# The last feed-forward layer computed with tokens as rows instead of transposed

### What is the reference?

```python
def tlin(x, w, s):
    return jnp.einsum('bsi,oi->bso', x, w) * s
def ffn(x):                               # x: tokens x 128
    h = silu(tlin(x, w1, s1)) * tlin(x, w2, s2)    # 512 features
    h = gelu(tlin(h, h1, sh1))
    h = gelu(tlin(h, h2, sh2))
    return tlin(h, w3, s3)                # 128 features
x = x + layernorm(attention(layernorm(x)))
x = x + layernorm(ffn(layernorm(x)))
```

### Which lines change?

The last layer takes the activations as stationary (a tile of 128 tokens) and moves the 128 columns of w3's block, so that the result has tokens on partitions. For each tile there are four blocks of features, each with a high and a low part. The step projects all of v first and then runs the layer tile by tile. VectorE multiplies the bank by the scales, which are now broadcast over all partitions, into z_tok, and takes the statistics from there. ScalarE no longer takes part and nothing of z is transposed. In the step without a following chunk, products of three feature blocks for three tiles go ahead into three banks, and the rest follows in the tail. The scales come by one more small DMA.

```diff
-        z_t = sb("z_t", [P, CHUNK])
+        z_tok = sb("z_tok", [P, TILES, DIM])
+        s3_wide = sb("s3_wide", [P, DIM])
         z_hat = sb("z_hat", [P, TILES, DIM])
-        z_tok = x_norm
         y_out = sb("y_out", [P, TILES, DIM])
...
-            def last_layer(f, blocks, with_lo, part=WHOLE):
+            def last_product(f, k, t, b, with_lo):
+
+                w = slice(W3 + k * DIM, W3 + (k + 1) * DIM)
+                ps = bank[b][:, cols(t)]
+                hi, lo = g2_hi[:, k, cols(t)], g2_lo[:, k, cols(t)]
+                if with_lo:
+                    pe.matmul(ps, hi, ffn_lo[:, w], start=(k == 0), stop=False)
+                pe.matmul(ps, hi, ffn_hi[:, w], start=(k == 0 and not with_lo), stop=False)
+                return pe.matmul(ps, lo, ffn_hi[:, w], start=False, stop=(k == KF - 1))
+
+            def last_layer(f, with_lo, part=WHOLE):
                 s, tiles, b0 = part
-                for k in blocks:
-                    pe.wait_ge(g2_hi_set, KF * f + k + 1)
-                    pe.wait_ge(g2_lo_set, KF * f + k + 1)
-                    last = weigh(bank[b0 + B_LAST][:, s], W3 + k * DIM, g2_hi[:, k, s], g2_lo[:, k, s],
-                                 k == 0, k == KF - 1, with_lo)
-                if KF - 1 in blocks:
-                    last.then_inc(w3_ps, 1)
-
-            def turn_z(f, tiles, to_bank):
-                pe.wait_ge(z_set, f + 1)
-                for t in tiles:
-                    last = pe.transpose(bank[to_bank][:, cols(t)], z_t[:, cols(t)], ident[:, :])
-                last.then_inc(z_tok_ps, 1)
+                for n, t in enumerate(tiles):
+                    for k in range(KF):
+                        if n == 0:
+                            pe.wait_ge(g2_hi_set, KF * f + k + 1)
+                            pe.wait_ge(g2_lo_set, KF * f + k + 1)
+                        last = last_product(f, k, t, b0 + B_LAST, with_lo)
+                last.then_inc(w3_ps, 1)
 
...
                     second_hidden_layer(f, with_lo, WHOLE, [KF - 1])
+                    if not ahead:
+                        for k in range(KF - 1):
+                            pe.wait_ge(g2_hi_set, KF * f + k + 1)
+                            pe.wait_ge(g2_lo_set, KF * f + k + 1)
+                            last_product(f, k, 0, 0, with_lo)
+                        for t in range(1, TILES - 1):
+                            for k in range(KF - 1):
+                                last_product(f, k, t, t, with_lo)
                     if ahead:
                         project_qk(i + 1)
-                    last_layer(f, range(KF - 1), with_lo)
-                    if ahead:
-                        project_v(i + 1, range(TILES // 2))
-                        last_layer(f, [KF - 1], with_lo)
-                        project_v(i + 1, range(TILES // 2, TILES))
+                        for n in range(2):
+                            pe.wait_ge(g2_hi_set, KF * f + B_V[n] + 1)
+                            project_v(i + 1, range(2 * n, 2 * n + 2))
+                        last_layer(f, with_lo)
                         pe.wait_ge(qk_set, i + 2)
-                        turn_z(f, range(TILES), B_TOK)
                         similarities(i + 1)
                         linear_scores(i + 1)
                         project_gate(i + 1, [1])
...
-                last_layer(CHUNKS - 2, [KF - 1], with_lo)
+                pe.wait_ge(g2_hi_set, KF * (CHUNKS - 1))
+                pe.wait_ge(g2_lo_set, KF * (CHUNKS - 1))
+                for t in range(TILES - 1):
+                    last_product(CHUNKS - 2, KF - 1, t, t, with_lo)
+                for k in range(KF):
+                    last = last_product(CHUNKS - 2, k, TILES - 1, 0, with_lo)
+                last.then_inc(w3_ps, 1)
                 gated_layer(fa, with_lo, a, range(KF // 2, KF))
-                turn_z(CHUNKS - 2, range(TILES), B_LAST_Z)
-                gated_layer(fb, with_lo, b, range(1))
-                pe.wait_ge(z_copied, 1)
-                gated_layer(fb, with_lo, b, range(1, 2))
+                pe.wait_ge(z_tok_set, CHUNKS - 1)
+                gated_layer(fb, with_lo, b, range(2))
                 first_hidden_layer(fa, with_lo, a, range(KF // 2))
                 gated_layer(fb, with_lo, b, range(2, KF))
                 first_hidden_layer(fa, with_lo, a, range(KF // 2, KF))
                 first_hidden_layer(fb, with_lo, b)
                 second_hidden_layer(fa, with_lo, a)
                 second_hidden_layer(fb, with_lo, b)
-                last_layer(fa, range(KF), with_lo, a)
-                last_layer(fb, range(KF), with_lo, b)
-                for f, (s, tiles, b0) in HALVES:
-                    turn_z(f, tiles, b0 + B_Z)
+                last_layer(fa, with_lo, a)
+                last_layer(fb, with_lo, b)
 
...
-            def scale_z(f, part=WHOLE):
-                s, tiles, b0 = part
-                act.wait_ge(w3_ps, f + 1)
-                act.mul(z_t[:, s], bank[b0 + B_LAST][:, s], col(C_S3)).then_inc(z_set, 1)
...
-                    scale_z(i - 1)
...
-            def z_statistics(f, b=B_TOK, tiles=range(TILES)):
-                dve.wait_ge(z_tok_ps, f + 1)
-                statistics("ffn", f, of_bank(b), tiles)
-
-            def z_normalize(f, b=B_TOK, tiles=range(TILES)):
+            def scale_z(f, part=WHOLE):
+                s, tiles, b0 = part
+                dve.wait_ge(w3_ps, f + 1)
+                a, b = tiles[0], tiles[-1] + 1
+                dve.tensor_tensor(z_tok[:, a:b, :],
+                                  bank[b0 + B_LAST][:, s].rearrange("p (t d) -> p t d", d=DIM),
+                                  s3_wide[:, :].unsqueeze(1).broadcast_to([P, b - a, DIM]),
+                                  ALU.mult).then_inc(z_tok_set, 1)
+
+            def scale_z_of_banks(f):
+
+                dve.wait_ge(w3_ps, f + 1)
+                for b, tiles in ((0, slice(0, TILES, TILES - 1)), (1, slice(1, 2)), (2, slice(2, 3))):
+                    z = z_tok[:, tiles, :]
+                    last = dve.tensor_tensor(z, bank[b][:, :].rearrange("p (t d) -> p t d", d=DIM)[:, tiles, :],
+                                             s3_wide[:, :].unsqueeze(1).broadcast_to([P, z.shape[1], DIM]),
+                                             ALU.mult)
+                last.then_inc(z_tok_set, 1)
+
+            def z_statistics(f, tiles=range(TILES)):
+                dve.wait_ge(z_tok_set, f + 1)
+                statistics("ffn", f, of(z_tok), tiles)
+
+            def z_normalize(f, tiles=range(TILES)):
                 dve.wait_ge(rstd_done["ffn"], f + 1)
-                normalize("ffn", z_hat, of_bank(b), z_hat_set, tiles=tiles)
+                normalize("ffn", z_hat, of(z_tok), z_hat_set, tiles=tiles)
...
                     quadratic_heads(i + 1)
+                    scale_z(f)
                     z_statistics(f)
                     bias_similarities(i + 1)
...
+            for f, part in HALVES:
+                scale_z(f, part)
+                z_statistics(f, part[1])
             for f, (s, tiles, b0) in HALVES:
-                z_statistics(f, b0 + B_Z, tiles)
-            for f, (s, tiles, b0) in HALVES:
-                z_normalize(f, b0 + B_Z, tiles)
+                z_normalize(f, tiles)
 
                 dve.wait_ge(z_hat_set, f + 1)
```

More of the change, by code:

```diff
@@ L58 @@
 C_LNG, C_LNB, C_BG, C_BQK, C_GAMMA, C_BETA = 0, 1, 2, 4, 5, 9
-C_S1, C_S2, C_SH1, C_SH2, C_S3 = 13, 17, 21, 25, 29
-VEC_COLS = 30
+C_S1, C_S2, C_SH1, C_SH2 = 13, 17, 21, 25
+VEC_COLS = 29
 QUAD_Q, LIN_Q, QUAD_K, LIN_K = range(4)
@@ L75, with build @@
 AX_X = mybir.AxisListType.X
-def build(nc, x, att_w, ffn_w, vectors, bias_v, b_out, rel_emb, one_hot, own_keys, identity, out):
+def build(nc, x, att_w, ffn_w, vectors, bias_v, b_out, w3_scale, rel_emb, one_hot, own_keys, identity, out):
     ctx = ExitStack()
@@ L178, in build @@
         bank = [ctx.enter_context(nc.psum_tensor(f"bank{b}", [P, CHUNK], F32)) for b in range(8)]
-        B_LAST, B_V, B_GATE, B_SIM, B_TURN, B_TURN1, B_TOK = 0, (1, 2), (4, 5), 5, 6, 0, 7
+        B_LAST, B_V, B_GATE, B_SIM, B_TURN, B_TURN1, B_TOK = 0, (1, 2), (4, 5), 5, 6, 7, 7
         B_SAME, B_OTHER = 6, 3
@@ L183, in build @@
         B_SAME0 = 0
-        B_LAST_Z, B_Z = 3, 1
         vec_in, att_in, x_loaded, res_loaded = sem("vec_in"), sem("att_in"), sem("x_loaded"), sem("res_loaded")
         rel_in, ident_in, bout_in, bias_in = sem("rel_in"), sem("ident_in"), sem("bout_in"), sem("bias_in")
+        s3_in = sem("s3_in")
         ffn_in = [sem(f"ffn_in{p}") for p in range(len(FFN_PIECES))]
@@ L227, in build @@
         h2_ps, g2_hi_set, g2_lo_set = sem("h2_ps"), sem("g2_hi_set"), sem("g2_lo_set")
-        w3_ps, z_set, z_tok_ps, z_copied, z_hat_set, out_ready = (
-            sem("w3_ps"), sem("z_set"), sem("z_tok_ps"), sem("z_copied"), sem("z_hat_set"), sem("out_ready"))
+        w3_ps, z_tok_set, z_hat_set, out_ready = (
+            sem("w3_ps"), sem("z_tok_set"), sem("z_hat_set"), sem("out_ready"))
```

(23 more changed lines are left out.)

### What did one profiled run look like?

The page is one execution under the profiler, slowest core; times in us unless marked ns, Lnnn a source line. Parts: engine busy times, 40 slices in busy tenths (PEclk is TensorE's granted clock), DMA queues, the critical chain, the costliest instruction groups (busy, mean ns, idle before and its releaser), DMA issues.

```text
span 312.1 us, 5003 instructions
## 1 busy us (share of the span) xinstructions
PE 288.0 (92%) x1560; PEld 242.7 (78%) x1560; DVE 246.5 (79%) x685; ACT 179.5 (58%) x292; POOL 131.0 (42%) x159
## 2 busy tenths in 40 slices
PE   7857964999999999999999999999999999999992
PEld 4646942888988888888988898888888898777991
DVE  4897886698688868996889868886899687766864
ACT  2635460565745583468556574558346855657991
POOL 1693754423473325523571346332551355112612
PEclk9995989899999999999999999999999999999998
DMA  6900002001020001101020102000110002000011
GB/s 154 379 0 3 0 2 69 0 1 36 2 67 0 25 9 38 30 0 34 0 67 0 34 0 67 0 7 27 38 29 0 0 0 67 0 2 0 3 34 34
DMA packets 13999, 9.81 MB, mean 31 GB/s; under 512 B 898, under 2 KB 13060, under 8 KB 13988
## 3 DMA queue, kind: packets, MB, share of 16 engines
q1 hardware_dynamic: 13600, 9.45, 9.9%
q10 hardware_dynamic: 388, 0.22, 0.4%
HBM read 7.57 MB, written 2.10 MB: 31 GB/s over the span
## 4 chain that ended last, share of the span: by engine, by line
PE 81%; DVE 8%; issue 4%; ACT 2%; DMA 2%; POOL 2%; SPq 1%; DVEq 0%; POOLq 0%; ACTq 0%
PE bank L399 26%; PE bank L402 25%; PE bank L375 8%; PE bank L385 5%; DMA x_in<-in_x 2%; PE bank L358 2%; PE bank L349 2%; PE bank L362 2%; DVE x_hat L751 2%; PE bank L464 1%; PE bank L393 1%; PE bank L326 1%; PE bank L328 1%; PE bank L327 1%; PE bank L329 1%
## 5 line engine op out<-in xcount | busy, mean ns | idle before, releaser
L648 ACT ACTIVATE gelu_t<-bank,vec 128x512 f32<-128x512 f32 (+1 forms) x72 | 47.2, 656 | 52.1 <-PE bank L402 51.7
L399 PE MATMUL bank<-h_hi,ffn_hi 128*128 128x512 f32 (+1 forms) x180 | 66.1, 376 | 0.0
L402 PE MATMUL bank<-h_lo,ffn_hi 128*128 128x512 f32 (+1 forms) x180 | 65.0, 370 | 0.0
L399 PE MATMUL bank<-g_hi,ffn_hi 128*128 128x512 f32 (+1 forms) x144 | 52.1, 371 | 0.0
L402 PE MATMUL bank<-g_lo,ffn_hi 128*128 128x512 f32 (+1 forms) x144 | 51.7, 369 | 0.0
L640 ACT ACTIVATE silu_h<-bank,vec 128x512 f32<-128x512 f32 (+1 forms) x36 | 23.0, 641 | 32.8 <-PE bank L402 32.8
L399 PEld LDWEIGHTS bank<-h_hi,ffn_hi 128*128 128x128 f32 x180 | 33.8, 188 | 6.3 <-issue 1.0
L402 PEld LDWEIGHTS bank<-h_lo,ffn_hi 128*128 128x128 f32 x180 | 33.8, 188 | 5.3
L880 DVE TENSOR_TENSOR h_lo<-gelu_t,h_hi 128x512 fp32r<-128x512 f32 (+1 forms) x36 | 26.7, 759 | 12.9 <-ACT h_hi L650 12.8
L1094 POOL TENSOR_SCALAR h_hi<-silu_h 128x512 fp32r<-128x512 f32 (+1 forms) x36 | 26.5, 736 | 24.5 <-DVE silu_h L860 24.5
L375 PE MATMUL bank<-weights,v_tok 128*128 128x256 f32 x128 | 32.3, 411 | 3.0 <-DVE weights L813 3.0
(11 more groups left out here) (129 smaller groups left out, 602.5 us busy)
## 6 DMA issues: line engine op xcount, KB each, us to landing
ffn<-in_ffn_w SPq DMA_DIRECT2D x5, 512.0 KB, 8.3
x_res<-in_x SPq DMA_DIRECT2D x8, 256.0 KB, 3.0
x_in<-in_x SPq DMA_DIRECT2D x7, 256.0 KB, 2.8
out_x<-y_out SPq DMA_DIRECT2D x7, 256.0 KB, 2.4
att<-in_att_w SPq DMA_DIRECT2D x1, 320.0 KB, 4.5
ffn<-in_ffn_w SPq DMA_DIRECT2D x1, 256.0 KB, 9.0
out_x<-y_out SPq DMA_DIRECT2D x2, 128.0 KB, 1.8
hot<-in_one_hot ACTq DMA_DIRECT2D x1, 128.0 KB, 3.3
```

What stands on the lines that cost most here:

```text
L399: pe.matmul(ps, ffn_hi[:, w], hi, start=start, stop=False)
L402: return pe.matmul(ps, ffn_hi[:, w], lo, start=False, stop=stop)
L648: act.activation(gelu_t[:, m, s], bank[b0 + m][:, s], ACT.Gelu, scale=col(scale + m))
```

### What were the times without the change?

| | |
|---|---|
| median of the timed runs | 312.88 us |
| profiled execution, its own time | 314.17 us |
| its span in the profile | 312.1 us |
| mean granted TensorE clock | 0.975 |
| PE busy | 288.0 us, 92% |
| DVE busy | 246.5 us, 79% |
| ACT busy | 179.5 us, 58% |
| POOL busy | 131.0 us, 42% |
| PE's share of the chain that ended last | 81% |

### What happened to the run time?

The edit cost 4.4% of the run time.

The changed kernel takes 326.62 us (median of 4 runs, 325.85 to 327.46) against 313.19 us before in the same comparison (311.96 to 313.56): a ratio of 1.0437, 95% interval 1.0397 to 1.0477. It is slower by 13.4 us.

What follows compares the result with a forecast made beforehand. The prediction took TensorE to bound the kernel: 312.9 us + 36 (narrow products) + 2 (VectorE's delay) - 0.5 (tail) = about 350 us, range 312 to 353 us.

Steps and rivals of the forecast that it cites:

- That TensorE's own time decides: Whole kernel: TensorE bounds it, on 81% of the chain that ended last, nearly without a gap in the loop.
- That a narrow fp32r product costs what an f32 product of the same shape costs, 0.214 us: Last layer's 32 products: 6.85 us in all, 4.5 us more per chunk, 36 us over eight chunks; chance 0.5.
- The rival that narrow products keep the wide rate and end near 313 us: Last layer: 0.058 us for 128 columns, about 1.9 to 2.3 us; VectorE's delay takes back TensorE's gain; chance 0.35.
- The rival at 0.117 us, by the weight loads, ending near 325 us: Last layer: loading weights holds each product near the transposes' price; layer 3.8 us, 1.4 us more per chunk; chance 0.15.
- VectorE's delay, put at 0.3 us a step: Loop: VectorE's added scale delays statistics and attention weights; about 0.3 us for each of six steps, 2 us.
- The 3.0 us that mix was said to wait for the attention weights: Mix: it already waits 3.0 us in all for VectorE's operations ending in the attention weights, which the scale precedes.
- The tail, put at 0.5 us less: Kernel's tail: loses the hop over ScalarE and gives about 0.5 us back.

### Why was the prediction wrong?

**The main cause.** The last layer's 32 products of 128 moving columns start 0.111 us apart, because each waits for the load of its own 128 stationary columns; the moving columns alone would need 0.058 us. They take 3.52 us per chunk where eight wide products and four transposes took 2.33 us, 1.19 us more and 9.5 us over eight chunks, the largest part of the 13.4. With 64 stationary columns instead of 128, still moving all 128, they start 0.060 us apart and the kernel is back at the time of before (ratio 1.0005); with 64 moving columns instead of 128 they still start 0.11 us apart and nothing is gained (ratio 1.0446). The kernel before, with its weights stationary and its last layer cut into such narrow products, has the same distance and took 330.67 us against 315.01; about 3.1 us of that is a wait for the last block of the activations that this form added. The Trainium skill, page "TensorE: Matmul & The Clock Gate", section "LDWEIGHTS (loading the stationary operand)", puts a load at its number of columns divided by 1.2, in ns: an estimate of 107 ns for 128 columns, and the trace agrees with 111 at a granted clock of 1.00.

**That TensorE's own time decides: right.** It bounds the loop, and of the 1.68 us by which a step grew (33.86 to 35.54 us), 1.19 are its products, net of the transposes.

**That a narrow fp32r product costs what an f32 product of the same shape costs, 0.214 us: wrong, and this is the step that failed.** It gave 4.5 us more per chunk and 350 us. The row of the attention's output projection that it came from holds sixteen instructions in 1.71 us, 0.107 us each, and an f32 product is two of them. The fp32r product is one instruction, with one load of 128 stationary columns, and costs 0.111 us. The row had the right price, per instruction, and it was doubled. Instead of 36 us for eight chunks TensorE's own work grew by 9.5 us (1.19 times eight).

**The rival that narrow products keep the wide rate and end near 313 us: half right.** They stream at that rate, as 0.060 us with 64 stationary columns shows, but streaming is not what they wait for. With 64 stationary columns its account holds: the kernel took 315.00 us against 315.01. **The rival at 0.117 us, by the weight loads, ending near 325 us: right**, though it was given only 0.15; the measured 326.6 us lies in the range, far from its likeliest value. That the time came so close is in part luck: its 1.4 us more per chunk measured 1.19, and the 2.3 us ahead of the loop, which no price of the product explains, filled the gap.

**VectorE's delay, put at 0.3 us a step: right in mechanism, too small, and from a misread row.** The scale, 0.69 us long, stands between the end of the layer and the similarities' reading. TensorE's two waits behind it grew by 0.44 us, and without the scale in the loop a step took 35.07 instead of 35.54 us: 0.47 us a step. Most of it, 0.32 us, is ahead of the second gate product, which the prediction didn't name, and 0.12 ahead of mix. The 3.0 us that mix was said to wait for the attention weights are no wait of the loop: they are one wait, in the start-up, and in the loop of the kernel before mix followed the transposes at once (0.43 us after them). TensorE's timeline before:

```profile
43.01 5.38 PE L375 MATMUL bank<-weights,v_tok 128*128 128x256 f32 x16 [3.04 <-DVE weights L813]
```

**The tail, put at 0.5 us less: too small.** From the start of the last mix to that of the last layer's last product the time grew by 2.3 us (49.7 to 52.0), as the narrow products of two more layers would have it (2.4). From that product's start to the end it fell from 7.2 to 6.2 us: 1.0 us came back there, where ScalarE's scale and the transposes are gone.

**What the sum left out.** In the profiled executions 2.3 us of the difference lie ahead of the loop. The extra DMA of the scales, alone in the kernel before, changed nothing (ratio 0.9995), and the start of the first gated layer ranged from 53.3 to 55.1 us in the other profiled executions, against 56.1 us in that of the changed kernel. What sets it was not settled, nor how much of the 13.4 us between the medians it makes.

### What carries over to other kernels?

At the full clock the distance between narrow products was the larger of two: the stream of the moving columns and the load of the stationary ones. So price a narrow product by both. Here 128 stationary fp32r columns cost 0.111 us, so 256 moving columns (0.118 us) just cover them and 128 cover half; turning this layer around to save transposes turned eight loads into 32 for the same 4096 moved columns, and eight wide products and four transposes (2.33 us) were cheaper than 32 narrow ones (3.52 us). And count a row of f32 matmuls by instruction, not by product, before taking its price elsewhere; an operation put ahead of what the busiest engine waits for can cost most of its length (0.47 of 0.69 us here), even on an engine that is 77% busy. And look whether a wait in the page's sum is one long wait of the start-up or many of the loop.

### What did the hardware show that was not expected?

With 64 instead of 128 columns moving in the last layer's products, the changed kernel was not only no faster but had slower steps in between. In every second step the similarities behind the layer took twice as long. TensorE's timeline of such a step, and of the next one:

```profile
192.50 1.96 PE L347 MATMUL bank<-head_t 128*128 128x128 f32 x8
194.26 1.90 PE L356 MATMUL bank<-head_t 128*128 128x128 f32 x8
195.97 1.09 PE L360 MATMUL bank<-head_t 128*128 128x128 f32 x8
...
229.16 1.14 PE L347 MATMUL bank<-head_t 128*128 128x128 f32 x8
230.13 1.06 PE L356 MATMUL bank<-head_t 128*128 128x128 f32 x8
231.03 1.06 PE L360 MATMUL bank<-head_t 128*128 128x128 f32 x8
```

The stretches of the slow step (stretch, its length; PE, PEld, DVE, ACT, POOL busy; the granted clock; DMA share, GB/s):

```profile
189.00:192.50 3.50, 3.50 (x34) 3.50 (x33) 1.00 (x2) 2.41 (x5) 2.06 (x2) 1.00 0.00 0
192.50:194.20 1.70, 1.70 (x10) 1.70 (x10) 1.46 (x5) 0.00 (x0) 0.00 (x0) 0.53 0.00 0
194.20:196.00 1.80, 1.80 (x11) 1.80 (x10) 1.61 (x7) 0.00 (x0) 0.89 (x2) 0.50 0.00 0
196.00:198.00 2.00, 2.00 (x16) 1.82 (x16) 1.04 (x4) 0.80 (x2) 0.33 (x1) 0.99 0.00 0
```

The granted clock is at 0.50, the lower of the two levels (1.2 GHz), right behind the products of 64 columns, although the profile has TensorE busy for all of the 3.50 us before. In another step it fell while the last of these products ran, and they then started 0.21 us apart instead of 0.11: the load-bound distance follows the clock. With 128 moving columns in the same place it stayed at 1.00 and the similarities took 0.94 us. A step with the drop took 36.7 us and one without 35.4 us, and the mean granted clock of the execution was 0.949 against 0.974 in the changed kernel. So TensorE lost its clock although the profile showed it fully busy. What differs from the changed kernel is that the products just before moved 64 columns and not 128; why every second step is spared is open. The Trainium skill, page "TensorE: Matmul & The Clock Gate", section "Back-to-back issue gap", gives about 81 ns for each matmul of 128 moving columns in a stream of loads and matmuls; this case's fp32r stream took 111 ns, and here the measurement decides.
